# Ones multiplied first on TensorE, and the selection of the first two tiles in f32r passes

### What is the reference?

```python
pw = x[:, pairs[:, 0]] * x[:, pairs[:, 1]]
tp = x[:, trips[:, 0]] * x[:, trips[:, 1]] * x[:, trips[:, 2]]
feats = jnp.concatenate([x, pw, tp], axis=1)
h = feats @ W + b                      # W: 43744 x 512, all in f32
mu = jnp.mean(h, axis=-1, keepdims=True)
var = jnp.var(h, axis=-1, keepdims=True)
hn = (h - mu) * jax.lax.rsqrt(var + LN_EPS) * gamma + beta
return jax.nn.relu(hn)
```

### What does the change do?

Five things. (1) VectorE fills a tile with ones and TensorE multiplies it with itself eight times before anything has landed; the sums go to a PSUM bank that the selection overwrites. (2) ScalarE copies `sel` (0 and 1, exact) to f32r and VectorE splits x in two f32r parts; the selection is two f32r passes per output instead of one f32 product, one tile's two outputs after the other's. (3) ScalarE casts the first tile of W before it copies the first factor, and VectorE splits it before it builds; in the first two units TensorE takes the passes with the high part of the features for all four quarters first, and then the low ones. (4) The loads of W after the second are issued from unit 2 on; x by rows and the bias are queued before the gather of pair tile 3, whose product is formed one unit later; VectorE waits for the bias one unit later. (5) The last quarter is normalized, passed through the relu and stored in two halves of its columns.

```diff
--- before.py
+++ after.py
@@ -89,6 +89,8 @@
 
 
 SELECTED = 2
+
+WARM = 8
 
 
 def selections():
@@ -405,7 +407,7 @@
             ("K", 3): 22, ("S", 3): 24, ("K", 4): 25, ("K", 5): 28, ("S", 4): 29,
             ("S", 5): 33, ("K", 6): PAIR_FIRST[1] + 4, ("S", 6): PAIR_FIRST[2] + 6}
 
-PROD_AT = {2: 3, 3: 4, 4: 8, 5: 9, 6: 11, 7: 12, 8: 17, 9: 18, 10: 20, 11: 21, 12: 23, 13: 24, 14: 27, 15: 28}
+PROD_AT = {2: 3, 3: 5, 4: 8, 5: 9, 6: 11, 7: 12, 8: 17, 9: 18, 10: 20, 11: 21, 12: 23, 13: 24, 14: 27, 15: 28}
 SUMS_AT = {5: 1, 10: 2, 20: 3, 26: 4, 30: 5, PAIR_FIRST[1] + 8: 6}
 
 FIRST_PACK, LAST_PACK = PAIR_FIRST[4] + 6, PAIR_FIRST[BIG - 1]
@@ -477,6 +479,10 @@
         acc_in = sem("acc_in")
         start_in = [sem("start_in_x"), sem("start_in_sel")]
         selected = sem("selected")
+        warm_set = sem("warm_set")
+        warm_ready = sem("warm_ready")
+        sel_ready = sem("sel_ready")
+        x_split = sem("x_split")
         factor_copied = sem("factor_copied")
         first_prod = sem("first_prod")
         first_hi = sem("first_hi")
@@ -574,10 +580,16 @@
 
 
         bias, x_at, sel_at = w_raw[:, RAW - 1, :], w_raw[0:D, CHUNKS - 1, :], w_raw[0:D, 2 * CHUNKS - 1, :]
+
+        sel_hi, x_hi, x_lo, warm = w_hi[0:D, RING - 2, :], w_hi[0:D, RING - 1, :], w_lo[0:D, RING - 1, :], w_lo[:, RING - 2, :]
         first_places = {CHUNKS - 1, 2 * CHUNKS - 1}
 
         def result(m):
             return (right, prod)[m // 2][:, m % 2, :]
+
+        def columns_of(m):
+
+            return [slice(0, OUT)] if m < BT - 1 else [slice(0, OUT // 2), slice(OUT // 2, OUT)]
 
 
 
@@ -696,9 +708,9 @@
                     later_loads.setdefault(max(q for q, first in enumerate(PAIR_FIRST) if first <= at.first), []).append(n)
             sp.dma_start(x_at, x_t).then_inc(start_in[0], 16)
             gather(2)
-            gather(3)
             sp.dma_start(scale[:, :, 0:D], x.rearrange("(m p) d -> p m d", p=P)).then_inc(x_in, 16)
             sp.dma_start(bias, b.to_broadcast([P, OUT])).then_inc(acc_in, 16)
+            gather(3)
             for f in range(GATHER, PT):
                 gather(f)
             for q in range(BIG):
@@ -725,9 +737,10 @@
             for dst, src in ((w_raw[:, NORM_AT, :], gamma), (w_raw[:, NORM_AT + 1, :], beta)):
                 sp.dma_start(dst, src.to_broadcast([P, OUT])).then_inc(norm_in, 16)
             for m in range(BT):
-                sp.wait_ge(relu_done, m + 1)
-                sp.dma_start(out[m * P:(m + 1) * P, :], result(m)).then_inc(stored, 16)
-            sp.wait_ge(stored, 16 * BT)
+                for n, k in enumerate(columns_of(m)):
+                    sp.wait_ge(relu_done, m + n + 1)
+                    sp.dma_start(out[m * P:(m + 1) * P, k], result(m)[:, k]).then_inc(stored, 16)
+            sp.wait_ge(stored, 16 * (BT + 1))
 
         @block.gpsimd
         def _(pool):
@@ -792,14 +805,14 @@
 
             act.dma_start(sel_at, sel).then_inc(start_in[1], 16)
             load_head(0)
-            head = 1
+            act.wait_ge(start_in[1], 16)
+            nc.scalar.copy(sel_hi, sel_at).then_inc(sel_ready, 1)
+            load_head(1)
+            head = 2
             for u, unit in enumerate(UNITS):
                 for kind, n in BUILDS_BEFORE.get(u + ACT_LEAD, []) if u + ACT_LEAD < N_UNITS else []:
                     build_hi(kind, n)
-                if u < SELECTED:
-                    act.wait_ge(selected, u + 1)
-                    nc.scalar.copy(right[:, u, :], psum[:, SELECT_BANK + 2 * u + 1, :]).then_inc(factor_copied, 1)
-                while head < len(HEAD) and LOADS[head].after_lo <= max(u - 1, 0):
+                while u > 1 and head < len(HEAD) and LOADS[head].after_lo <= max(u - 1, 0):
                     load_head(head)
                     head += 1
                 if u == 3:
@@ -819,12 +832,16 @@
                     act.wait_ge(w_landed[LOADS[unit.load].kind], landed(unit.load))
                 nc.scalar.copy(w_hi[0:rows, unit.ring:unit.ring + unit.width, :],
                                w_raw[0:rows, unit.raw:unit.raw + unit.width, :]).then_inc(hi_ready, 1)
+                if u < SELECTED:
+                    act.wait_ge(selected, u + 1)
+                    nc.scalar.copy(right[:, u, :], psum[:, SELECT_BANK + 2 * u + 1, :]).then_inc(factor_copied, 1)
             for m in range(BT):
                 act.wait_ge(veps_ready, m + 1)
                 nc.scalar.activation(small[:, m, 1:2], small[:, m, 0:1], ACT.Sqrt).then_inc(root_ready, 1)
-                act.wait_ge(normed, m + 1)
                 o = result(m)
-                nc.scalar.activation(o, o, ACT.Relu).then_inc(relu_done, 1)
+                for n, k in enumerate(columns_of(m)):
+                    act.wait_ge(normed, m + n + 1)
+                    nc.scalar.activation(o[:, k], o[:, k], ACT.Relu).then_inc(relu_done, 1)
 
         @block.vector
         def _(dve):
@@ -919,6 +936,14 @@
                     in1=acc[:, at.m, :] if ACC_LAST[at.m] else bias, op0=ALU.mult, op1=ALU.add).then_inc(drained, 1)
                 ACC_LAST[at.m] = n + 1
 
+            nc.vector.memset(sums[:, 0:2, :], 1.0).then_inc(warm_set, 1)
+            dve.wait_ge(warm_set, 1)
+            nc.vector.tensor_copy(warm, sums[:, 0:2, :].rearrange("p a b -> p (a b)")).then_inc(warm_ready, 1)
+            dve.wait_ge(start_in[0], 16)
+            nc.vector.tensor_copy(x_hi, x_at).then_inc(x_split, 1)
+            dve.wait_ge(x_split, 1)
+            nc.vector.tensor_tensor(x_lo, x_at, x_hi.bitcast(F32), ALU.subtract).then_inc(x_split, 1)
+
             done = 0
             for u, unit in enumerate(UNITS):
                 for f in PRODS_BEFORE.get(u, []):
@@ -927,12 +952,12 @@
                     sums_of(SUMS_AT[u])
                 for kind, n in BUILDS_BEFORE.get(u, []):
                     build_lo(kind, n)
+                split_lo(u)
                 if u < SELECTED:
                     build_first(u)
-                split_lo(u)
                 while own and max(ADDS[own[0]].unit - ADD_LEAD, ADDS[own[0]].lo - 1) <= u:
                     add(own.pop(0))
-                if u == 2:
+                if u == 3:
                     dve.wait_ge(acc_in, 16)
                     dve.wait_ge(x_in, 16)
                     dve.wait_ge(scales_ready, 1)
@@ -969,17 +994,25 @@
                 after(nc.vector.scalar_tensor_tensor(out=yy, in0=y, scalar=veps, in1=y, op0=ALU.mult, op1=ALU.mult))
                 after(nc.vector.tensor_scalar(c, yy, -0.5, 1.5, ALU.mult, ALU.add))
                 after(nc.vector.tensor_tensor(rstd, y, c, ALU.mult))
-                nc.vector.scalar_tensor_tensor(out=o, in0=o, scalar=rstd, in1=w_raw[:, NORM_AT + 1, :],
-                                               op0=ALU.mult, op1=ALU.add).then_inc(normed, 1)
+                for k in columns_of(m):
+                    nc.vector.scalar_tensor_tensor(out=o[:, k], in0=o[:, k], scalar=rstd, in1=w_raw[:, NORM_AT + 1, k],
+                                                   op0=ALU.mult, op1=ALU.add).then_inc(normed, 1)
 
         @block.tensor
         def _(pe):
-            pe.wait_ge(start_in[0], 16)
-            pe.wait_ge(start_in[1], 16)
-            for c in range(2 * SELECTED):
-                last = nc.tensor.matmul(psum[:, SELECT_BANK + c, :], w_raw[0:D, 2 * CHUNKS - 1, c * P:(c + 1) * P], x_at, start=True, stop=True)
-                if c % 2:
-                    last.then_inc(selected, 1)
+            pe.wait_ge(warm_ready, 1)
+            for _ in range(WARM):
+                nc.tensor.matmul(psum[:, SELECT_BANK + 3, :], warm[:, 0:P], warm, start=True, stop=True)
+            pe.wait_ge(sel_ready, 1)
+            pe.wait_ge(x_split, 1)
+            for f in range(SELECTED):
+                places = [(psum[:, SELECT_BANK + c, :], sel_hi[:, c * P:(c + 1) * P]) for c in (2 * f, 2 * f + 1)]
+                for to, one in places:
+                    nc.tensor.matmul(to, one, x_hi, start=True, stop=False, skip_group_check=True)
+                pe.wait_ge(x_split, 2)
+                for to, one in places:
+                    last = nc.tensor.matmul(to, one, x_lo, start=False, stop=True, skip_group_check=True)
+                last.then_inc(selected, 1)
 
             def three(bank, hi, lo, ring, start, stop, rows=P):
                 wh = w_hi[0:rows, ring, :]
@@ -998,6 +1031,22 @@
             built = free = 0
             for u, unit in enumerate(UNITS[:N_UNITS - LAST]):
                 pe.wait_ge(lo_ready, u + 1)
+                if u < SELECTED:
+
+                    hi, lo = tile_place(unit.tiles[0])
+                    pe.wait_ge(first_hi, u + 1)
+                    for m in range(BT):
+                        for k, wk in enumerate((w_hi, w_lo)):
+                            nc.tensor.matmul(psum[:, unit.banks[m], :], columns(hi, m), wk[:, unit.ring, :],
+                                             start=unit.opens and k == 0, stop=False, skip_group_check=True)
```

(8 more changed lines are left out.)

### What did one profiled run look like?

One profiled execution on the slowest core, in us unless ns is written; L12 is line 12 of the kernel. 1 busy time (PEld: TensorE's weight loads), 2 busy tenths in 40 slices (PEclk: granted clock), 3 DMA queues, 4 the chain that ended last, 5 costly groups with the idle time before them and its releaser, 6 DMA issues.

```text
span 877.2 us, 10597 instructions
## 1 busy us (share of the span) xinstructions
PE 858.5 (98%) x3734; PEld 702.0 (80%) x3734; DVE 750.5 (86%) x918; ACT 322.4 (37%) x374; POOL 5.1 (1%) x23
## 2 busy tenths in 40 slices
PE   8999899999999999999999999999999999999996
PEld 5778688778888788888888888888888888787885
DVE  3998998999898989899988898898988958587796
ACT  2333234344333334333334333333344424242431
POOL 2000000000000000000000000000000000000000
PEclk9999999999999999999999999999999999999998
DMA  8979321414264566663919439174291362718501
GB/s 242 279 216 307 110 72 37 150 54 156 96 214 139 185 221 172 236 164 112 317 63 318 138 109 322 52 254 133 96 321 48 97 193 73 240 61 268 134 1 48
DMA packets 77997, 141.40 MB, mean 161 GB/s; under 512 B 9305, under 2 KB 9305, under 8 KB 77945
## 3 DMA queue, kind: packets, MB, share of 16 engines
q1 hardware_dynamic: 65689, 117.86, 42.6%
q10 hardware_dynamic: 12256, 22.88, 7.6%
HBM read 126.09 MB, written 14.61 MB: 160 GB/s over the span
## 4 chain that ended last, share of the span: by engine, by line
PE 83%; DVE 10%; issue 3%; SPq 2%; DMA 2%; ACT 0%; DVEq 0%; ACTq 0%
PE psum L987 28%; PE psum L989 28%; PE psum L988 28%; DVE acc L917 4%; DVE w_lo L890 2%; SPq L674 1%; DVE a_lo L883 1%; DMA w_raw<-w 1%; DVE w_raw L907 1%; DMA w_raw<-b 1%; DVE prod L862 0%; SPq L663 0%; SPq L653 0%; ACT w_hi L820 0%; SPq L688 0%
## 5 line engine op out<-in xcount | busy, mean ns | idle before, releaser
L987 PE MATMUL psum<-w_hi,a_hi 128*128 128x512 f32 x1242 | 486.0, 391 | 7.2 <-DVE w_lo L890 4.4
L988 PE MATMUL psum<-w_lo,a_hi 128*128 128x512 f32 x1242 | 484.2, 390 | 0.0
L989 PE MATMUL psum<-w_hi,a_lo 128*128 128x512 f32 x1242 | 484.0, 390 | 0.0
L820 ACT CAST w_hi<-w_raw 128x1024 fp32r<-128x1024 f32 (+1 forms) x328 | 285.9, 890 | 488.7 <-DVE w_raw L907 217.1
L890 DVE TENSOR_TENSOR w_lo<-w_raw,w_hi 128x1024 fp32r<-128x1024 f32 (+1 forms) x328 | 328.0, 1016 | 35.2 <-ACT w_hi L820 34.0
L987 PEld LDWEIGHTS psum<-w_hi,a_hi 128*128 128x128 f32 x1242 | 233.6, 188 | 63.5 <-DVE w_lo L890 11.5
L989 PEld LDWEIGHTS psum<-w_hi,a_lo 128*128 128x128 f32 x1242 | 233.7, 188 | 48.9
L988 PEld LDWEIGHTS psum<-w_lo,a_hi 128*128 128x128 f32 x1242 | 233.7, 188 | 47.8
L917 DVE SCALAR_TENSOR_TENSOR acc<-psum,scale,acc 128x512 f32<-128x512 f32 x296 | 206.8, 746 | 64.7 <-PE psum L989 64.4
L907 DVE TENSOR_TENSOR w_raw<-w_raw 128x1024 f32<-128x1024 f32 (+1 forms) x136 | 155.3, 1142 | 3.6 <-DMA w_raw<-w 3.2
L862 DVE TENSOR_TENSOR prod<-left,right 128x512 f32<-128x512 f32 (+1 forms) x50 | 34.2, 685 | 4.4 <-DMA w_raw<-b 4.0
(11 more groups left out here) (32 smaller groups left out, 43.1 us busy)
## 6 DMA issues: line engine op xcount, KB each, us to landing
w_raw<-w SPq DMA_DIRECT2D x16, 1536.0 KB, 9.3
w_raw<-w SPq DMA_DIRECT2D x12, 1024.0 KB, 6.6
w_raw<-w SPq DMA_DIRECT2D x14, 768.0 KB, 5.0
w_raw<-w SPq DMA_DIRECT2D x8, 1280.0 KB, 7.9
w_raw<-w SPq DMA_DIRECT2D x18, 512.0 KB, 7.0
q_list<-prod ACTq DMA_DIRECT2D x35, 256.0 KB, 3.2
left<-q_list SPq DMA_DIRECT2D x9, 512.0 KB, 9.1
p_list<-prod ACTq DMA_DIRECT2D x16, 256.0 KB, 6.2
```

The source lines that it names most:

```text
L820: nc.scalar.copy(w_hi[0:rows, unit.ring:unit.ring + unit.width, :], w_raw[0:rows, unit.raw:unit.raw + unit.width, :]).then_inc(hi_ready, 1)
L987: nc.tensor.matmul(psum[:, bank, :], hi, wh, start=start, stop=False, skip_group_check=True)
L988: nc.tensor.matmul(psum[:, bank, :], hi, wl, start=False, stop=False, skip_group_check=True)
L989: return nc.tensor.matmul(psum[:, bank, :], lo, wh, start=False, stop=stop, skip_group_check=True)
```

### How fast was the old version?

| | before |
|---|---|
| median of 3 runs | 879.75 us (878.95 to 879.85) |
| profiled execution, its time | 879.0 us |
| profiled execution, its span | 877.2 us |
| TensorE busy | 858.5 us (98%) |
| VectorE busy | 750.5 us (86%) |
| ScalarE busy | 322.4 us (37%) |
| mean DMA rate | 161 GB/s |

### Did it help?

The kernel needs nearly the same time, 0.29% less.

The changed kernel takes 876.69 us (median of 7 runs, 874.79 to 877.63) against 878.95 us for the kernel before on the same chips (median of 7 runs, 878.46 to 880.21): a ratio of 0.9971, 95% interval 0.9962 to 0.9981, so 2.26 us or 0.3% faster. The profiled execution took 876.86 us with a span of 874.8, against 879.0 and 877.2.

A forecast was written before the change was run, and what follows sets the result against it. TensorE, busy 98% of the span, was taken to bound nearly the whole kernel. From 879.75 us, 2.4 (earlier stream), 2.0 (clock) and 0.3 (end) were subtracted: 875.05, stated as 875.1, range 873.3 to 877.9.

The forecast's parts named there:

- The stream starts 2.4 us sooner, near 8.8: At the kernel's start: the stream of three-pass products, beginning at 11.29 us before, would begin about 2.4 us sooner.
- 7 plus 0.6, 0.7 and 0.4: At the start: first factors near 7 us, then copy 0.6, product 0.7 and cast 0.4 until tile 1's high part.
- The ones raise the clock before the first tile, 2.0 us: At the start: fast spacing by the first tile, some ten products saving 0.2 us each, 2.0; without it 877.1 us.
- The bias wait of VectorE goes, and it gets ahead as TensorE does: Early in the kernel: VectorE's 3.97 us bias wait, until 19.06, would go, letting it gain as much as TensorE; no separate term.
- Later loads of W might starve TensorE, the way to slower: W loads after the second, issued later, might land 6 us late, giving about 882 us; chance of slower 0.03.
- The last quarter in halves, 0.3: At the end: last normalization (0.75) and relu (0.63) overlap in halves, last store half as large, saving 0.3 us.

### Why was the prediction right in direction and twice too large?

The kernel was forecast to go from 879.75 to 875.1 us, 4.7 us faster, in a range of 873.3 to 877.9. It measured 876.69 against 878.95, 2.26 us faster.

The main cause of the gain: TensorE's stream of products, which fills 98% of the span, starts at 9.66 us instead of 11.29. Nothing else in the trace gives more than 0.4 us. Two parts of the change are shown to be needed. With the selection back in f32 (and no ones) TensorE was held until 11.47 and the kernel took 878.94 us, no faster than before. With the old queue order (the bias loaded behind the gather of pair tile 3, and that tile's product and the wait for the bias a unit sooner) it took 880.38 us, 1.3 us slower than before. A third, the order of work in the first two units, has its share open: with it put back the kernel took 877.98 us, 1.2 us of the 2.3 lost, but in that trace the stream started at 9.72 all the same, and 0.9 us of the loss came at 761 us, in a wait for a late tile of W. Such a wait near that place, of 0.23 to 0.71 us, stands in the traces of five of the eight kernels, that of the kernel before (0.23) among them, and not in that of the changed kernel; what sets it was not found.

- **The stream starts 2.4 us sooner, near 8.8.** Right in kind, too large: 1.63. (Its own terms, 7 plus 0.6, 0.7 and 0.4, give 8.7, which is 2.6 before 11.29.) The first factor was forecast near 7; its copy began at 7.74, for the selection began only at 5.63, behind the ones, and the last of its first four slow passes was done at 7.70. Nor could it have helped to be there sooner: the first tile of W landed at 7.06, and with the ones left out, when the factor was selected earlier, the stream still began at 9.62. From the copy of the factor to the stream it is 1.92 us now, about the 1.8 forecast, and was 3.31 before (7.98 to 11.29).

- **The ones raise the clock before the first tile, 2.0 us.** This is the step that failed. It said that f32r products, not the f32 ones, raise the clock and that with ones first it would be up by the first tile. In the profiled execution the twelve passes of the first unit still took 4.96 us, 0.43 apart, and the fast spacing came at about 14.2. The time with the ones left out, 877.04 us, cannot be told from that with them. The ground for it does not hold either. Before, f32 products had run for 7.16 us without raising the clock, and this was put down to their type; but in the changed kernel f32r products ran without a gap from 1.92 to 9.41 us, and the spacing stayed slow as well. Two causes showed. Eight ones, 3.4 us, do not raise the clock every time: sixteen did in the traced execution, and then the first unit took 2.85 us. And where eight did raise it, in two other traces, it was lost again over the idle time before the stream: with the old order of work (2.28 us idle) it fell some 0.9 us after the last product and read 0.50, the 1.2 GHz level, until about 15.2; with the old queue order (1.79 us idle) it still read 1.00 up to 10.0 us and fell just as the stream began. In the run with sixteen it held over 1.03 us idle. So the length of the gap alone does not tell these three apart. The Trainium skill, TensorE: Matmul & The Clock Gate, What's actually happening, says that "the default state is throttled, and activity releases the throttle", and that the number of slow products varies from run to run; the traces agree with both (of three traces with eight ones, two show fast spacing in the selection and the changed kernel's own does not).

- **The bias wait of VectorE goes, and it gets ahead as TensorE does.** Right, and worth far more than it was given: it stood in the sum as no more than the condition of the rest. An earlier stream without it is a loss. With the old queue order the W load and the stores that the sooner splits release go out before the bias, which lands near 20.3, and these transfers are the likely cause, though no run moved them alone; TensorE waited 7.1 us for splits instead of 4.1, and the kernel lost 3.5 us (1.3 us slower than before instead of 2.3 faster). The new order of work alone, added to the kernel before, made it 2.2 us slower, with the same wait of VectorE at 7.62 us instead of 3.97. The Trainium skill, DMA: Bandwidth & Descriptors, Queues, rings and completion order, says that SyncE's and ScalarE's queues run on the same 16 DMA engines. The traces are in keeping with it without showing it: the bias took 5.2 us to land when issued at 7.1 and 7.2 us when issued at 13.1 behind ScalarE's transfers.

- **Later loads of W might starve TensorE, the way to slower.** It did not happen: TensorE's waits in the stream were 6.9 us, 7.3 before.

- **The last quarter in halves, 0.3.** From the start of the last sum to the end of the span it was 6.9 us after and 7.2 before. The two traces show it; no run was made for it alone.

The sum as measured in the traces: 1.63 by the start, 0.4 by less waiting in the stream, most of it at 761 us (which was not forecast, and is not put down to any part of the change), 0.3 at the end, and nothing by the clock: 2.4 us of span. What stays open is how often eight ones raise the clock in time. The mean granted clock of each run says something of it: 6.8 us at 0.50 take some 0.004 off the mean, by estimate, and the run whose trace shows them has 0.994. No run without ones has 0.995 or less; of the runs with eight, 7 of 11 with the old order of work have it, 8 of 10 with the old queue order, and one of the seven of the changed kernel (876.06 us). In these the ones raised the clock and it was lost again; a clock that rose and held does not show by this sign. The changed kernel's fastest run, 874.79 us, could be such a case, but the fastest without ones is 875.07.

### What carries over to other kernels?

When several waits end within a microsecond of each other, take the path apart before pricing one of them: here a busy TensorE, the landing of a tile, and the order of two splits each held the start. The new order alone made the kernel slower, and with the f32 selection left as it was the rest of the change, without the ones, gave nothing. When one part is put back, hold the two traces together along the whole span before the difference in time is called its price: here 0.9 us of 1.3 came 750 us later. A start that comes earlier also releases loads and stores earlier; queue ahead of them whatever a later wait needs. Warm-up products must last until the clock is seen to rise and must run close up to the real work: read the spacing of the first real products, in more than one trace.

### What did the runs show of the hardware?

- The clock can be lost in a short gap, and the length of the gap alone does not tell. With the old order of work the last selection pass ended at 7.44 us and the granted clock fell near 8.35 (0.75 as the mean of 8.20 to 8.50, then 0.50). With the old queue order it read 1.00 from 9.7 to 10.0, some 1.8 us after the last pass, and 0.53 as the mean of 10.0 to 11.0. With sixteen ones it held over 1.03 us.
- 7.16 us of unbroken f32 products on 64 rows did not bring the fast spacing: it came about 4.5 us into the f32r stream (15.7) in the kernel before, and about 3.3 us into it (14.8) with the f32 selection put back. Nor did 7.5 us of unbroken f32r products (eight on 128 rows, then eight on 64) in the changed kernel: it came about 4.6 us into the stream (14.2).
- The granted clock of a window reads 1.00 at the start of the traces, although products are 0.43 us apart; it shows 0.50 only after a fall within the trace. Early in a span the spacing is the thing to read.
